# An attention and mixture-of-experts kernel: one transfer for three rows of maxima, the table load behind the row loads, a shorter chain for the maxima, and two moves of small steps

**Profiler page.** The page is one execution under the profiler, slowest core; times in us unless marked ns, Lnnn a source line. Parts: engine busy times, 40 slices in busy tenths (PEclk is TensorE's granted clock), DMA queues, the critical chain, the costliest instruction groups (busy, mean ns, idle before and its releaser), DMA issues.

```text
span 1700.3 us, 67734 instructions
## 1 busy us (share of the span) xinstructions
PE 1428.5 (84%) x29626; PEld 963.5 (57%) x29626; DVE 1140.3 (67%) x2468; ACT 797.6 (47%) x1408; POOL 542.0 (32%) x555
## 2 busy tenths in 40 slices
PE   3376498888988989888889998989988888898897
PEld 1233255555655556555558666666656665666665
DVE  7275467878787786867653466777766666656672
ACT  2133134555455454544442255555545554545454
POOL 2244212222222222211333133444433333433343
PEclk9788558999799797977985589999989997979799
DMA  3665655776566565555555467667757665666553
GB/s 87 134 171 148 178 177 168 214 216 199 151 193 201 159 180 172 161 150 158 173 177 147 133 178 192 189 186 205 201 164 198 177 185 165 182 172 186 151 140 93
DMA packets 264392, 289.55 MB, mean 170 GB/s; under 512 B 45289, under 2 KB 195938, under 8 KB 264272
## 3 DMA queue, kind: packets, MB, share of 16 engines
q1 hardware_dynamic: 150400, 230.92, 45.0%
q10 hardware_dynamic: 102400, 50.35, 12.4%
q0 software_dynamic: 11472, 6.83, 2.8%
HBM read 173.84 MB, written 116.43 MB: 171 GB/s over the span
## 4 chain that ended last, share of the span: by engine, by line
PE 52%; DVE 23%; DMA 8%; SPq 6%; issue 5%; DVEq 2%; ACT 2%; POOL 1%; ACTq 1%; another core or an unknown queue 0%; POOLq 0%
PE PS L727 45%; DVE tops L1622 12%; DMA Q<-mparts 6%; PE PS L1086 5%; DVE dq_s L1648 3%; SPq L512 1%; SPq L432 1%; SPq L399 1%; DVE top L1603 1%; DVEq L1601 1%; ACT PT L1277 1%; DVE KT L1539 1%; DVE Ym L1653 1%; PE PS L1074 1%; DMA dq_s<-dq_d 1%
## 5 line engine op out<-in xcount | busy, mean ns | idle before, releaser
L1622 DVE TRANSPOSE_TENSOR_REDUCE tops<-PS 128x16 f32<-128x512 f32 x1024 | 699.7, 702 | 301.9 <-PE PS L727 295.7
L727 PE MATMUL PS<-Q,K 65*32 65x512 bf16 (+26 forms) x11904 | 722.7, 340 | 142.8 <-DVE tops L1622 73.8
L1277 ACT ACTIVATE PT<-PS 128x512 f32<-128x512 f32 x1024 | 594.6, 598 | 523.4 <-PE PS L727 470.8
L727 PEld LDWEIGHTS PS<-Q,K 65*32 65x32 bf16 (+1 forms) x11904 | 335.3, 102 | 354.7 <-DVE tops L1622 125.0
L668 POOL COPY WP<-PT 128x768 f32<-128x768 f32 x128 | 105.3, 823 | 841.5 <-PE PS L727 827.4
L727 PE MATMUL PS<-PT,Vst 128*9 128x256 f32 (+7 forms) x7552 | 366.8, 302 | 0.5 <-ACT PT L1277 0.5
L727 PE MATMUL PS<-WT,eye 96*32 96x96 bf16 (+2 forms) x4352 | 302.4, 213 | 4.6 <-DMA WT<-aj_d 3.3
L727 PEld LDWEIGHTS PS<-PT,Vst 128*9 128x9 f32 x7552 | 185.0, 95 | 72.6 <-issue 28.6
L727 PEld LDWEIGHTS PS<-WT,eye 96*32 96x32 bf16 x4352 | 190.4, 103 | 31.7 <-issue 7.2
L687 POOL TENSOR_TENSOR ajp<-dq_s,ajp 128x508 bf16<-128x508 f32 x128 | 148.8, 1163 | 10.4
L1312 ACT ACTIVATE ajp<-PS 128x508 bf16<-128x508 f32 x128 | 76.7, 599 | 88.1 <-PE PS L727 88.1
(11 more groups left out here) (205 smaller groups left out, 1056.4 us busy)
## 6 DMA issues: line engine op xcount, KB each, us to landing
aj_d<-ajp SPq DMA_DIRECT2D x256, 192.0 KB
WT<-aj_d ACTq DMA_DIRECT2D x256, 192.0 KB, 3.0
dq_d<-dq_e SPq DMA_DIRECT2D x64, 512.0 KB, 4.0
dq_s<-dq_d SPq DMA_DIRECT2D x64, 512.0 KB
TOE<-toe_d SPq DMA_DIRECT2D x33, 768.0 KB
Q<-q_img SPq DMA_DIRECT2D x128, 120.0 KB, 2.6
K<-k_img SPq DMA_DIRECT2D x128, 120.0 KB, 2.7
q_img<-PT SPq DMA_DIRECT2D x48, 128.0 KB, 2.4
```

The lines of the kernel that those rows point to most:

```text
L727: return pe.matmul(o, l, r, start=start, stop=stop, skip_group_check=True)
L1277: act.activation(PT[:, TILE + N * J + 512 * half:TILE + N * J + 512 * half + 512], PS[:, 2 + u % 2, :], ACT.Exp).then_inc(s2_read, 1)
L1622: dve.tensor_reduce(tops[:, (h + 1) % 2, s // 2, 16 * (s % 2):16 * (s % 2) + 16], PS[:, s % 2, :].rearrange("p (c i) -> p c i", i=TILE), A ...
```

**Timings so far.**

| | us |
|---|---|
| median of 3 runs | 1708.11 |
| lowest and highest of them | 1687.08, 1716.86 |
| the profiled execution | 1702.14 |
| its span, first to last instruction | 1700.3 |
| PE busy | 1428.5 (84%) |
| DVE busy | 1140.3 (67%) |
| ACT busy | 797.6 (47%) |
| mean granted clock of TensorE | 0.864 of full |

**Reference program.**

```python
qkv = (x @ w_qkv.T).reshape(B, N, 3, H, hd).transpose(2, 0, 3, 1, 4)
q, k, v = (qkv[0] * scale, qkv[1], qkv[2])
attn = einsum('bhid,bhjd->bhij', q, k)
attn = attn + take_along_axis(einsum('bhid,hdm->bhim', q, rpe_k_table), idx)
attn = attn + swapaxes(take_along_axis(einsum('bhjd,hdm->bhjm', k * scale, rpe_q_table), idx), 2, 3)
attn = softmax(attn)
out = einsum('bhij,bhjd->bhid', attn, v)
out = out + einsum('inbh,hnd->bhid', segment_sum(attn by bucket), rpe_v_table)
...
x = layernorm(x);  result = x_in + out @ w_proj.T + b_proj + experts(x)
```

**Modification.**

- SP: the three transfers of `mparts` become one (from 96 partitions to three rows). The `TOE` load moves from ahead of them to behind the loads of Q1 and K1.
- DVE: `mx` and the first part are both reduced straight from PSUM, each remainder is taken once in f32 (`mx`) and once in bfloat16 (`mparts`), on other partitions; five operations in place of six, with one semaphore wait in place of four.
- DVE: the `max` and `match_replace` operations on `KT` move from slots 5, 10, 12, 15 to slots 3, 5, 6, 7.
- ACT: the copy of `Oev` moves from slot 4 to slot 2.
- PE: its counts for `mrow_in` go from 48 to 16.

```diff
+LISTING = (3, 5, 6, 7)
...
-        mx = sb("mx", [TILE, 3, TILE])
-        mparts = sb("mparts", [TILE, 3, TILE], BF16)
+        mx = sb("mx", [2 * TILE, TILE])
+        mparts = sb("mparts", [3 * TILE, TILE], BF16)
...
+                if h == hm:
+                    load_distances(h + 3)
+                if on(0):
+                    sp.wait_ge(mparts_ready, h + 1)
+                    sp.dma_start(Q2[ROW_M:ROW_M + 3, h % PAIR, :].rearrange("p (c j) -> p c j", j=TILE),
+                                 mparts[:, :]).then_inc(mrow_in, 16)
+                if on(2):
+                    if h + 1 >= 0:
+                        sp.wait_ge(s1_ready, SLOTS * (h + 1) + 1)
+                    load_rows(h + 2, Q1, K1, rows1_in)
                 if on(-1) and fresh(h - 1):
                     wait(sp, y_psum, h - 1)
...
-                if on(0):
-                    sp.wait_ge(mparts_ready, h + 1)
-                    for n in range(3):
-                        sp.dma_start(Q2[ROW_M + n:ROW_M + n + 1, h % PAIR, :].rearrange("p (c j) -> p c j", j=TILE),
-                                     mparts[:, n, :]).then_inc(mrow_in, 16)
...
-                    if s == 4 and on(-2):
+                    if s == 2 and on(-2):
                         act.wait_ge(rel_done, h - 1)
...
-                if s in (5, 10, 12, 15) and 3 <= j:
-                    r, replace = divmod(4 * (j - 3) + (5, 10, 12, 15).index(s), 2)
+                if s in LISTING and 3 <= j:
+                    r, replace = divmod(4 * (j - 3) + LISTING.index(s), 2)
...
-                        dve.tensor_reduce(mx[:, 0, :], PS[0:TILE, 6, 0:P].rearrange("p (g j) -> p j g", g=4), AX.X, ALU.max,
-                                          negate=True).then_inc(top_read, 1)
+                        dve.tensor_reduce(mx[whole, :], columns, AX.X, ALU.max, negate=True)
+                        dve.tensor_reduce(mparts[whole, :], columns, AX.X, ALU.max, negate=True).then_inc(top_read, 1)
                         dve.drain()
-                        hstep(dve.tensor_copy(mparts[:, 0, :], mx[:, 0, :]), 1)
-                        hstep(dve.tensor_tensor(mx[:, 1, :], mx[:, 0, :], mparts[:, 0, :], ALU.subtract), 2)
-                        hstep(dve.tensor_copy(mparts[:, 1, :], mx[:, 1, :]), 3)
-                        hstep(dve.tensor_tensor(mx[:, 2, :], mx[:, 1, :], mparts[:, 1, :], ALU.subtract), 4)
-                        dve.tensor_copy(mparts[:, 2, :], mx[:, 2, :]).then_inc(mparts_ready, 1)
+                        dve.tensor_tensor(mx[rest, :], mx[whole, :], mparts[whole, :], ALU.subtract)
+                        dve.tensor_tensor(mparts[rest, :], mx[whole, :], mparts[whole, :], ALU.subtract).then_inc(max_step, 1)
+                        dve.wait_ge(max_step, h + 1)
+                        dve.tensor_tensor(mparts[2 * TILE:3 * TILE, :], mx[rest, :], mparts[rest, :],
+                                          ALU.subtract).then_inc(mparts_ready, 1)
```

More of the change, by code:

```diff
@@ L886, in second_unit @@
                 if u == 0:
-                    own(mrow_in, 48 * (h + 1))
+                    own(mrow_in, 16 * (h + 1))
                 own(s2_read, SLOTS * h + u - 1)
@@ L1029, in iteration @@
                         if s == 14:
-                            take(ins, mrow_in, 48)
+                            take(ins, mrow_in, 16)
                         if s == 15:
@@ L1604, in iteration @@
                     if s == 1 and on(0):
-                        def hstep(ins, m):
-                            ins.then_inc(max_step, 1)
-                            dve.wait_ge(max_step, 4 * h + m)
+                        whole, rest = slice(0, TILE), slice(TILE, 2 * TILE)
+                        columns = PS[0:TILE, 6, 0:P].rearrange("p (g j) -> p j g", g=4)
                         dve.wait_ge(top_psum, h + 1)
                         wait(dve, s2_ready, SLOTS * (h - 1) + 1)
-                        dve.tensor_reduce(mx[:, 0, :], PS[0:TILE, 6, 0:P].rearrange("p (g j) -> p j g", g=4), AX.X, ALU.max,
-                                          negate=True).then_inc(top_read, 1)
+                        dve.tensor_reduce(mx[whole, :], columns, AX.X, ALU.max, negate=True)
+                        dve.tensor_reduce(mparts[whole, :], columns, AX.X, ALU.max, negate=True).then_inc(top_read, 1)
                         dve.drain()
-                        hstep(dve.tensor_copy(mparts[:, 0, :], mx[:, 0, :]), 1)
-                        hstep(dve.tensor_tensor(mx[:, 1, :], mx[:, 0, :], mparts[:, 0, :], ALU.subtract), 2)
-                        hstep(dve.tensor_copy(mparts[:, 1, :], mx[:, 1, :]), 3)
-                        hstep(dve.tensor_tensor(mx[:, 2, :], mx[:, 1, :], mparts[:, 1, :], ALU.subtract), 4)
-                        dve.tensor_copy(mparts[:, 2, :], mx[:, 2, :]).then_inc(mparts_ready, 1)
+                        dve.tensor_tensor(mx[rest, :], mx[whole, :], mparts[whole, :], ALU.subtract)
[3 more added lines that the diff above has]
+                                          ALU.subtract).then_inc(mparts_ready, 1)
                     if on(1):
```

8 lines of the change are left out of this document (1 added, 7 removed).

**Predicted.** PE, whose matmuls hold 45% of the span, waits for maxima queued behind `TOE`, with half clock behind. Terms 62.6 + 19 + 14 + 22 + 20 + 2 = 139.6 off 1702 give 1562, plus 3: 1565 us, own range 1545 to 1590.

**After the run.** New time over old: 0.911, so faster.

The changed kernel took **1542.71 us** (median of 4 runs, 1538.06 to 1561.08); the kernel before 1701.19 beside it (4 runs, 1687.08 to 1716.86). The ratio is 0.911, with an interval of 0.900 to 0.923: 158 us less, where 139.6 were forecast, and 22 under the forecast time of 1565. On another chip six runs of the same changed kernel had a median of 1554.86 (experiment e10), 145 us under the kernel before beside it, so the forecast was 10 to 22 us too high.

A forecast was written before the change was run, and what follows sets the result against it.

The forecast's parts named there:

- The wait and its place: Heads 31 to 59: maxima queue behind `TOE` in odd heads; moving it removes waits and half clock behind them, 62.6 us.
- The plain head: Late head without wait or clock fall: taken as 19.15 us, the base from which the stage's surplus was counted.
- The maxima's chain: DVE, from `mx` to tile 1's reading: 0.3 us less in each of 64 heads, 19 us.
- The copy to `Oev`: ACT, slot 4 to slot 2: gain 0 to 0.1 us a head, taken as 0.
- The list operations: DVE, moved to slots 3 to 7, which have room: 1.0 us in each of 14 list heads, 14 us.
- The clock: Heads 3 to 22: of three falls to half clock, two and half of the third go, 22 us.
- Heads 23 to 28: 28.4 us above early heads, from waits for the maxima and half clock; 20 us of it taken as gain.
- A: Rival: maxima still late, `dq_s` being ahead of them; half of the 62.6 stays, 1596 us; chance 0.12.
- B: Rival: one transfer to three rows uses 3 engines, not 16, and is slow; 1627 us; chance 0.04.
- C: Rival: DVE piles up in list heads, slots 3 to 7 too full, early clock falls stay; 1611 us; chance 0.06.
- D: Rival: clock falls elsewhere, each costing 8.2 us; four more give 1598 us; chance 0.10.
- E: Rival: `TOE` late for `near()` in 32 odd heads, 1738 us, chance 0.02; smaller wait, near 1610, 0.03.

The follow-up runs named there:

- e10: The changed kernel, unchanged, run on another chip as the measure for e11, e9 and one further run: 1554.86 us, ratio to before 0.925.
- e1: Kernel before, with only the `TOE` load moved behind the loads of Q1 and K1: 1603.63 us, ratio 0.946.
- e6: Changed kernel, with only the `TOE` load put back ahead of the maxima's transfer: 1650.2 us, ratio to before 0.965.
- e0: Kernel before, unchanged, profiled once more: 1692.74 us (one run).
- e2: Kernel before, with the maxima's three transfers made one at the old place, the six old DVE operations writing to other partitions: 1668.91 us, ratio 0.984.
- e9: Changed kernel, with the list operations on `KT` back in slots 5, 10, 12 and 15: 1577.75 us.
- e7: Changed kernel, with the maxima sent in three transfers again, still ahead of `TOE`: 1565.84 us.
- e11: Same kernel as e7, run again beside the changed kernel on one chip: 1572.12 us against 1554.86.
- e3: Kernel before, with only the changed kernel's shorter maxima chain on DVE, still three transfers behind `TOE`: 1685.84 us, ratio 0.996.
- e4: Kernel before, with only the copy of `Oev` on ACT moved from slot 4 to slot 2: 1697.24 us, ratio 1.001.
- e5: Kernel before, with only the list operations on `KT` moved to slots 3, 5, 6, 7: 1688.24 us, ratio 0.996.

**Why the prediction was right, and where it was not.**

**The wait and its place.** Confirmed as put: the maxima were late because they stood behind `TOE`. e1 does only this and gives 5.4%, e6 undoes only this and loses 4 to 5% of the time. The term (62.6 us, all that heads 31 to 59 had above plain heads) was sized on one execution: 533.2 is 0.5 above 29 x 18.37, so that surplus did go to nothing. In e0 it was larger, 624.4 - 29 x 18.73 = 81 us. The time on record, 1542.7, is 2 us below the prediction's own range of 1545 to 1590 and inside the range of 1540 to 1620; e10's 1554.9 is inside both. From profile to profile the span shrank by 163.2 us, 23.6 more than the sum of 139.6, and 13.5 of these lie in heads 31 to 59.

**The plain head, the step that was mis-sized.** The forecast for heads 31 to 59 was 547, measured 533.2. The prediction took 19.15 us for a plain late head and only the chain off it. Of the 0.78 us by which the head got shorter, 0.42 was there in one execution of the old kernel only, 0.19 is the chain and 0.18 `Oev`. 29 times 0.42 is 12 us, and nearly the whole error of the stage. The cure would have been a second profile; the even heads of the first were no check, since they all had the piece. The error also went into the list term, which set an early head without the piece (20.1) against this late one with it.

**The maxima's chain.** Predicted 0.3 us a head, measured 0.2 from `mx` to tile 1's reading (1.26 to 1.06) and 0.19 on the head. The operations were right, one by one; the assumed overlap of the next reading with the third subtraction (0.08) did not occur: it starts 0.03 after the subtraction's end (1230.14 to 1230.17). The prediction put the cost of writing to other partitions at nothing; it is this lost overlap, which e2 shows with the old operations at 0.14 a head. The term shrinks from 19 to 12 us.

**The copy to `Oev`.** Predicted 0, measured 0.18 a head, 11 us over 62 heads. The prediction asked only whether it delays tile 0's exponential, and it does not; it did delay the two exponentials behind it, and through them tile 8.

**The list operations.** Predicted 1.0 us in 14 heads, measured 1.4 in most (19.85 to 18.45) and 0.8 in the last of each four, with the room in slots 3 to 7 that was worked out: 18.45 is a plain head within 0.1. Together with the falls it brought 22.9 us (e9); the prediction had 14 and a part of its 22 for this.

**The clock.** Three of the 14 list heads lie ahead of head 3, so by the prediction's terms heads 3 to 22 come out 39 us shorter (19 x 20/64 + 11 + 22). They are 42.2 shorter, but e10's execution gives 397.2 instead of 386.8 with clock 0.96. That agreement is partly luck. Of the three falls that were priced, those in heads 10 and 16 come back in e0 and e1, the one in head 20 doesn't. Heads 23 to 28: 24.2 against 20 and 2.

**The rivals.** A, the maxima still late: in small part. PE still waits for them in four heads, 7.0 us in all (6.5 in e10's profile). With the lists in their old slots (e9) the waits are 2.8 us over the whole span, so what is left of them comes with the move of the lists. B, one transfer slow: no, it is issued in 0.73 us, lands 5.8 us after `top` in odd late heads (median), a microsecond before PE needs it, and three are 17 us slower. The trace has 4 semaphore updates for the one transfer and 16 for each of the three, which fits fewer engines at work, as the rival had it, at no cost that shows. C, DVE piling up in list heads: no. D, the clock falling elsewhere: not in heads 31 to 59 (1.00), but heads 2, 6, 17, 25 and 26 still spend a part at half clock, and what e10 has above the first profile is of this kind. E, `TOE` late: no, it lands some 4 us ahead of `near()`; with three transfers (e7, e11) and in e1 PE does wait for it once or twice. The prediction's 4.3 us a head for E is where the time would equal that of before; to be 2% slower would take 5.5.

**The sum.** The terms were each near, and the parts alone were not: e3, e4 and e5 give 0.4%, 0 and 0.4%, none of them clear of nothing, while in the changed kernel the plain head is 0.36 us shorter, as the chain and `Oev` together make it, and the lists are worth 22.9 us. For the lists e5 shows the waits for the maxima growing in the old order. For the chain and for `Oev` it is not shown that the waits took back the gain. The prediction counted the parts with the order changed, which was the right base. The clear gain that it gave 0.95 came.

**What to carry to other kernels.**

Look at what stands ahead of a small transfer in its queue before making the transfer itself smaller: the place was worth 5.4%, merging three into one 1% in the finished kernel. A part that gains nothing alone can be worth its full price once the stall behind it is gone (here the lists), so judge parts in single heads without stalls and by taking them out of the finished kernel. And take the cost of a plain stretch from more than one profile where 0.4 us is multiplied by the number of heads.

**What the runs showed that was not expected.**

- One execution had 0.4 us more in every late head than all later ones, at the same clock and with the same instructions: 19.1 against 18.73 for head 48, in the wait for the last matmul of `near()` (1.40 against 0.85).
- A faster DVE makes the maxima later: with list heads 1.4 us shorter, the waits of heads 3 to 22 grow from 2.6 to 14.1 us (e5), since SP's queue keeps its length.
- One transfer in place of three is worth 17 us in a kernel whose late heads take the same time either way (e11 against e10).
- Small operations of the same length cost 0.1 us more when the last of them writes to other partitions than it reads, since the reading behind it no longer overlaps it (e2 and the changed kernel).
- Two idle pieces of PE of 0.73 and 0.52 us, 2.3 us apart, are followed by a fall of the granted clock in four heads of e9 and by none in five others. In the unchanged order on DVE the same two heads, 10 and 16, fell in three executions of three. With the first piece gone, those of the list heads 3 to 24 in the changed kernel's first profile that have no wait all keep full clock.
